# Block sums of tokens formed tile by tile during attention, and a new order for the hand-over to the first feed-forward pass

**Trace summary.** How to read it: one execution, slowest core, us unless ns; L and a number is a source line. 1 busy time by engine, 2 the same in 40 slices (tenths; PEclk the granted TensorE clock), 3 DMA queues, 4 the chain that set the end, 5 groups by cost and what they waited for, 6 DMA issues and landing times.

```text
span 1745.4 us, 20883 instructions
## 1 busy us (share of the span) xinstructions
PE 1671.2 (96%) x7672; PEld 1384.9 (79%) x7672; DVE 1108.3 (63%) x1604; ACT 631.6 (36%) x1141; POOL 521.4 (30%) x423
## 2 busy tenths in 40 slices
PE   6899999999598999999999999999999999999997
PEld 5788888887477787878888888878888888888886
DVE  7865677776746465555565686965555655554676
ACT  3223344445232332323235554423322323344550
POOL 3520455545634444444420110621111211110005
PEclk9999999999799999999999999999999999999999
DMA  7221467647233545444558866654444444477772
GB/s 280 109 84 42 163 197 226 217 166 263 84 107 125 208 143 172 139 163 153 186 172 314 280 204 194 223 173 168 137 141 141 133 145 157 163 258 257 227 242 97
DMA packets 148049, 307.65 MB, mean 176 GB/s; under 512 B 12528, under 2 KB 29040, under 8 KB 145136
## 3 DMA queue, kind: packets, MB, share of 16 engines
q1 hardware_dynamic: 147952, 306.38, 52.0%
HBM read 206.96 MB, written 99.36 MB: 176 GB/s over the span
## 4 chain that ended last, share of the span: by engine, by line
PE 84%; DVE 7%; DMA 4%; POOL 2%; issue 1%; ACT 1%; SPq 1%; DVEq 0%; POOLq 0%; ACTq 0%
PE ps L331 25%; PE ps L333 25%; PE ps L332 25%; PE ps L1862 3%; DMA res<-x_dram 2%; PE ps L1755 2%; PE ps L1807 2%; PE ps L1863 1%; DVE xc L1226 1%; PE ps L1808 1%; DVE slots L1226 1%; DMA x_dram<-x_tile 1%; DVE y_all L1670 1%; DVE norm_l_stats L1207 0%; DVE norm_x_stats L1207 0%
## 5 line engine op out<-in xcount | busy, mean ns | idle before, releaser
L1226 DVE TENSOR_TENSOR slots<-w_raw,slots 128x512 fp32r<-128x512 f32 x498 | 397.7, 820 | 259.3 <-ACT slots L1044 259.2
L331 PE MATMUL ps<-xc,slots 128*128 128x512 f32 x1208 | 479.5, 397 | 40.7 <-DVE xc L1226 21.7
L332 PE MATMUL ps<-xc,slots 128*128 128x512 f32 x1208 | 476.4, 394 | 0.0
L333 PE MATMUL ps<-xc,slots 128*128 128x512 f32 x1208 | 476.3, 394 | 0.0
L1044 ACT CAST slots<-w_raw 128x512 fp32r<-128x512 f32 x504 | 301.2, 620 | 481.5 <-PE ps L333 475.0
L331 PEld LDWEIGHTS ps<-xc,slots 128*128 128x128 f32 x1208 | 230.8, 191 | 92.1 <-DVE xc L1226 22.9
L333 PEld LDWEIGHTS ps<-xc,slots 128*128 128x128 f32 x1208 | 230.3, 191 | 49.0
L332 PEld LDWEIGHTS ps<-xc,slots 128*128 128x128 f32 x1208 | 231.1, 191 | 47.7
L331 PE MATMUL ps<-slots 128*128 128x512 f32 x572 | 222.9, 390 | 0.0
L332 PE MATMUL ps<-slots 128*128 128x512 f32 x572 | 222.8, 390 | 0.0
L333 PE MATMUL ps<-slots 128*128 128x512 f32 x572 | 222.8, 389 | 0.0
(11 more groups left out here) (175 smaller groups left out, 2417.5 us busy)
## 6 DMA issues: line engine op xcount, KB each, us to landing
w_raw<-hsp_dram SPq DMA_DIRECT2D x154, 256.0 KB, 3.9
hsp_dram<-hs SPq DMA_DIRECT2D x20, 1792.0 KB, 8.5
w_raw<-wffn SPq DMA_DIRECT2D x134, 256.0 KB, 3.7
w_raw<-wffn SPq DMA_DIRECT2D x64, 512.0 KB, 6.2
w_raw<-wdt_dram SPq DMA_DIRECT2D x88, 256.0 KB, 3.7
wgt_dram<-tt SPq DMA_DIRECT2D x21, 1024.0 KB, 8.3
w_raw<-wgt_dram SPq DMA_DIRECT2D x84, 256.0 KB, 2.7
wdt_dram<-tt SPq DMA_DIRECT2D x11, 1024.0 KB, 5.3
```

What stands on the lines that cost most here:

```text
L331: pe.matmul(dst, stat(HIGH), mov(HIGH), start=first, stop=False, skip_group_check=reread)
L332: pe.matmul(dst, stat(HIGH), mov(LOW), start=False, stop=False, skip_group_check=reread)
L333: return pe.matmul(dst, stat(LOW), mov(HIGH), start=False, stop=last, skip_group_check=reread)
L1226: return dve.tensor_tensor(dst, src, high.bitcast(F32), ALU.subtract)
```

**Starting point.**

| | us |
|---|---|
| median of 3 runs | 1748.77 (1746.2 to 1749.12) |
| profiled execution, own time | 1747.18 |
| its span | 1745.4 |
| TensorE matmul busy | 1671.2 (96%) |
| VectorE busy | 1108.3 (63%) |
| ScalarE busy | 631.6 (36%) |
| GpSimd busy | 521.4 (30%) |

**Computes.**

```python
def _L0_attn_ref(x, Wqkv, bqkv, Wo, bo):
        ...
        qkv = jnp.einsum('bsc,cf->bsf', x, Wqkv) + bqkv
        qkv = qkv.reshape(B, S, 3, d)
        q, k, v = (qkv[:, :, 0], qkv[:, :, 1], qkv[:, :, 2])
        scale = 1.0 / jnp.sqrt(jnp.float32(d)).astype(x.dtype)
        attn = jnp.einsum('bqd,bkd->bqk', q, k) * scale
        attn = jax.nn.softmax(attn, axis=-1)
        out = jnp.einsum('bqk,bkd->bqd', attn, v)
        return jnp.einsum('bqd,dc->bqc', out, Wo) + bo

    def _L0_ffn_ref(x, W_gate, W_up, W_down):
        ...
        xt = x.reshape(-1, x.shape[-1])
        up = xt @ W_up.T
        gate = jax.nn.silu(xt @ W_gate.T)
        y = gate * up @ W_down.T
        return y.reshape(out_shape)
    x = L0_attn_x
    x = x + _layernorm(_L0_attn_ref(_layernorm(x, axis=-1), L0_attn_Wqkv, L0_attn_bqkv, L0_attn_Wo, L0_attn_bo), axis=-1)
    x = x + _layernorm(_L0_ffn_ref(_layernorm(x, axis=-1), L0_ffn_W_gate, L0_ffn_W_up, L0_ffn_W_down), axis=-1)
    return x
```

**Change tried.**

- The token sums S1 to S4 of the first pass are formed on GpSimd for one tile of 128 tokens at a time in attention steps 9 to 12 (`first_sums`), stored to `xs_dram`, and loaded whole at the hand-over. VectorE and GpSimd make no sums of whole token blocks there any more.
- Around the hand-over: GpSimd forms the low parts of four weight slots instead of seven, VectorE those of the other three and of A11; the last four copies of probabilities, the splits and the work of the last two attention tiles stand in a new order; the residual rows of these two tiles have a buffer of their own, as have their results, and are loaded together.
- The weight sums of pair 1 are formed in attention, stored, and loaded back into `tt`; they were formed by GpSimd inside the head.
- A late tile is loaded in pair 2 of its cycle, as before; its row statistics are taken in pair 3 (before: 2), it is normed and transposed in pairs 4 and 5 (before: 3 and 4) and stored in pair 6 (before: 5).
- In the second pass, the LayerNorm steps of the first pass's last output block are spread over twice as many gate products.

```diff
@@ -143,7 +143,11 @@
 
 
 def pair_loads(p):
-    return 32 * (p // 2 + 1 + p % 2)
+    return 32 * ((KP + 1 - pair_buffer(p)) // 2 + p // 2 + 2 - p % 2)
+
+
+def sum_rank(p):
...
@@ -159,8 +163,11 @@
     return KP - 1 if p == MIXED else (p - 1) // 2
 
 
-def late_tile(p):
-    return (p - 2) // 4 if 2 <= p < 18 else None
+LATE_LOAD, LATE_STATS, LATE_NORM, LATE_MORE, LATE_STORE = 2, 3, 4, 5, 6
+
+
+def late_tile(p, stage):
+    return (p - stage) // 4 if (p - stage) % 4 == 0 and 0 <= p - stage < 4 * TPB else None
 def transformer_block(nc, x, xt, wqkv, bqk, bv, wo, bo, wffn, out):
...
@@ -201,12 +208,12 @@
 
     xc = [at(f"xc{i}", 16 * i, [2, KH, BLOCK], F32R) for i in range(7)]
     xc_raw = [at(f"xc_raw{i}", 16 * i + 8, [KH, BLOCK]) for i in range(7)]
-    s4_raw = at("s4_raw", 128, [KH, BLOCK])
     last_w = at("last_w", 0, [2 * KP, 2, BLOCK], F32R)
     last_res = at("last_res", 88, [TPB, C])
     y_all = at("y_all", 112, [4, TPB, BANK])
     e1 = [at("e1_even", 112, [BLOCK]), at("e1_odd", 126, [BLOCK])]
-    e1_first = at("e1_first", 136, [BLOCK])
+    e1_first = at("e1_first", 148, [BLOCK])
...
-    xt_tile = at("xt_tile", 148, [KC, P])
+    xt_tile = [at("xt_even", 188, [KC, P]), at("xt_odd", 148, [KC, P])]
+    xp_tile = at("xp_tile", 176, [2, KH, P])
+    s_tile = at("s_tile", 180, [4, KH, P])
     tt = at("tt", 152, [4, BLOCK])
     w_raw = at("w_raw", 160, [RING, BLOCK])
     slots = at("slots", 176, [SLOTS, 2, BLOCK], F32R)
...
                 sp.wait_ge(xq_evicted, 2 * u + g + 1)
                 b = u // TPB
                 sp.dma_start(xq_dram[b // 2, b % 2, g, :, :, cols(u % TPB)], tile).then_inc(xq_stored, 16)
 
-            def load_xc(P_, slot, block, g, dst=None):
-                sp.dma_start((xc_raw[slot] if dst is None else dst)[:],
-                             xq_dram[P_, block, g]).then_inc(xc_loaded[slot], 16)
+            def load_xc(P_, slot, block, g):
+                sp.dma_start(xc_raw[slot][:], xq_dram[P_, block, g]).then_inc(xc_loaded[slot], 16)
+
+            def load_first_sum(slot):
+                sp.dma_start(xc_raw[slot][:], xs_dram[(S1, S2, S3, S4).index(slot)]).then_inc(xc_loaded[slot], 16)
+
+            def load_partner(i):
+                sp.wait_ge(xs_done, 4 * i)
+                sp.wait_ge(xq_stored, 32 * (i + 1))
+                for g in range(2):
+                    sp.dma_start(xp_tile[:, g, :, :], xq_dram[0, 0, g, :, :, cols(i)]).then_inc(xp_loaded, 16)
+
+            def store_first_sums(i):
+                sp.wait_ge(xs_done, 4 * i + 4)
+                for j in range(4):
+                    sp.dma_start(xs_dram[j, :, :, cols(i)], s_tile[:, j, :, :]).then_inc(xs_stored, 16)
 
             load_residual(0)
             load_wd(0)
...
@@ -508,7 +538,6 @@
             for t in range(2, TILES):
                 if t == TILES - 1:
                     sp.wait_ge(q_low, TILES)
-                    sp.wait_ge(xq_stored, 32 * (LNT - 1))
                     load_xc(0, A11, 0, 0)
                     sp.wait_ge(s_ready, 4 * TILES)
                     load_xc(0, A12, 0, 1)
...
@@ -519,25 +548,41 @@
                         load_wd(t)
                 if t == KP + 1:
                     load_rest()
+                    load_pair(1, pair_buffer(0))
+                if t == KP + 2:
+                    store_sums(1)
                     load_pair(0)
+                if t >= 4:
+                    for g in range(2):
+                        store_xq(t - 4, g, xt_tile[t % 2][:, KH * g:KH * g + KH, :])
+                if t == 2 * TPB:
+                    load_partner(0)
+                if 2 * TPB < t <= 3 * TPB:
+                    store_first_sums(t - 2 * TPB - 1)
+                    if t < 3 * TPB:
+                        load_partner(t - 2 * TPB)
+                if t == TILES - 1:
+                    sp.wait_ge(pt_ready, 4 * TILES)
+                    sp.dma_start(x_last[:], x[(TILES - 2) * P:TILES * P, :].rearrange(
+                        "(i p) c -> p i c", i=2)).then_inc(x_res_loaded, 16)
+                    sp.wait_ge(xs_stored, 64 * TPB)
+                    sp.wait_ge(pv_ready, TILES)
+                    load_first_sum(S1)
+                    load_first_sum(S3)
+                    load_first_sum(S2)
+                store_x1(t - 2)
+                if t < TILES - 1:
+                    next_residual(t - 2)
                 if t == KP + 3:
                     store_sums(0)
                     store_rest_sum()
-                if t >= 4:
-                    for g in range(2):
-                        store_xq(t - 4, g, xt_tile[:, KH * g:KH * g + KH, :])
-                if t == TILES - 1:
-                    load_xc(0, S4, 0, 1, s4_raw)
-                    sp.wait_ge(w_low, SLOTS)
-                    sp.wait_ge(wrt_stored, 16)
-                    load_pair(1)
-                store_x1(t - 2)
-                next_residual(t - 2)
-            sp.wait_ge(pv_ready, TILES)
-            load_xc(0, S2, 1, 0)
-            load_xc(0, S3, 0, 0)
-            store_x1(TILES - 2)
-            next_residual(TILES - 2)
+            sp.wait_ge(w_low, SLOTS)
+            sp.wait_ge(wgt_stored, 48)
+            load_pair(1)
+            sp.wait_ge(a_copied, HALF * TILES)
+            load_first_sum(S4)
+            sp.wait_ge(w_low, pair_last(0, 0, T_OF) + 1)
+            sp.dma_start(tt[:], wgt_dram[:, 1, :, :].rearrange("q p n -> p q n")).then_inc(t1_loaded, 16)
 
...
@@ -599,20 +644,22 @@
                 if p + 2 < PAIRS:
                     sp.wait_ge(w_low, pair_last(0, p, range(PRODS)) + 1)
                     load_pair(p + 2)
-                if p + 1 < PAIRS:
+                if p == 0:
+                    sp.wait_ge(x1_stored, 16 * (TILES - 2))
+                    store_x1(TILES - 2)
+                    store_x1(TILES - 1)
+                elif p + 1 < PAIRS:
                     store_sums(p + 1)
-                if p == 0:
-                    store_x1(TILES - 1)
-                if late_tile(p) is not None:
-                    i = late_tile(p)
-                    if p % 4 == 2:
-                        if i == 0:
-                            sp.wait_ge(x1_stored, 16 * TILES)
-                        sp.wait_ge(xq_stored, 32 * (LNT + i))
-                        load_late(i)
-                    if p % 4 == 1:
-                        for g in range(2):
-                            store_xq(LNT + i, g, res[:, 1, cols(g, BLOCK)].rearrange("p (k t) -> p k t", k=KH))
+                i = late_tile(p, LATE_STORE)
+                if i is not None:
+                    for g in range(2):
+                        store_xq(LNT + i, g, res[:, 1, cols(g, BLOCK)].rearrange("p (k t) -> p k t", k=KH))
+                i = late_tile(p, LATE_LOAD)
+                if i is not None:
+                    if i == 0:
+                        sp.wait_ge(x1_stored, 16 * TILES)
...
                                    ALU.subtract).then_inc(t_ready, 1)
-                pool.wait_ge(t_ready, 4 * p + 1)
+                pool.wait_ge(t_ready, 4 * n + 1)
                 pool.tensor_tensor(tt[:, TT2, :], w_raw[:, raw + Q22, :], tt[:, TT1, :],
                                    ALU.subtract).then_inc(t_ready, 1)
-                if p > 0:
+                if p > 1:
                     pool.wait_ge(w_low, pair_alloc(0, p - 1, 5) + 1)
-                pool.wait_ge(t_ready, 4 * p + 3)
+                pool.wait_ge(t_ready, 4 * n + 3)
                 pool.tensor_tensor(tt[:, TT4, :], w_raw[:, raw + Q21, :], tt[:, TT2, :],
                                    ALU.subtract).then_inc(t_ready, 1)
+
+            def first_sums(i):
+                xt = xt_tile[(TPB + i) % 2]
+                a21, a22 = xt[:, 0:KH, :], xt[:, KH:KC, :]
+                pool.wait_ge(xq_evicted, 2 * (TPB + i) + 2)
+                pool.wait_ge(xp_loaded, 32 * i + 32)
+                if i > 0:
+                    pool.wait_ge(xs_stored, 64 * i)
...
+                pool.tensor_tensor(s_tile[:, 1, :, :], s_tile[:, 0, :, :], xp_tile[:, 0, :, :],
+                                   ALU.subtract).then_inc(xs_done, 1)
+                pool.wait_ge(xs_done, 4 * i + 3)
+                pool.tensor_tensor(s_tile[:, 3, :, :], xp_tile[:, 1, :, :], s_tile[:, 1, :, :],
+                                   ALU.subtract).then_inc(xs_done, 1)
 
             def pool_low(n):
                 pool.wait_ge(w_high, n + 1)
                 pool.tensor_tensor(operand(n, LOW), source(n), operand(n, HIGH).bitcast(F32),
                                    ALU.subtract).then_inc(w_low, 1)
 
-            def first_low(h):
-                wait_xc_high(pool, 0, A11, h)
-                pool.tensor_tensor(piece(xc[A11], h, LOW), piece(xc_raw[A11], h), piece(xc[A11], h, HIGH).bitcast(F32),
-                                   ALU.subtract).then_inc(a11_low, 1)
-
             def attend(t):
+                if t == TILES - 1:
+                    for n in range(POOL_LOWS):
+                        pool_low(n)
```

(213 more changed lines are left out.)

127 lines of the change are left out of this document (76 added, 51 removed).

**Estimate beforehand.** TensorE, busy for 96% of the span, was taken to set the end nearly everywhere. Late tiles 14.8 + 6 and hand-over 15 + 4 us made 40 us, so 1709 us, 8 times in 10 between 1698 and 1725.

**After the run.** Change in run time: -2.6%.

The kernel takes 1703.13 us (median of 4, 1700.55 to 1705.14) against 1747.65 us before in the same session (1746.2 to 1749.12). The ratio is 0.9744, with a 95% interval from 0.9727 to 0.9762: faster by 2.6%. The profiled execution has a span of 1700.2 us, before 1745.4.

What follows compares the result with a forecast made beforehand.

Steps and rivals of the forecast that it cites:

- Where the time could come from: Whole kernel: TensorE, 96% busy, sets the end; only its waits (21.7 and 14.8 us) and clock lost behind them can be won.
- The late tiles: First pass: a load a whole pair, about 20 us, before its statistics removes all 14.8 us of waits, plus 6 us clock.
- The clock's share: Behind the four late-tile waits: clock 0.84 for 10 us, about 1.6 us each, so some 6 us more come back.
- The hand-over: Attention to first pass: 15 of 21.7 us of waits won and 4 us of clock, VectorE staying nearly as full as TensorE.
- The term for the waits: At the hand-over: 15 of TensorE's 21.7 us of waits for low parts of token operands would be won.
- the longest piece of waiting: At the hand-over: in the longest of three pieces of TensorE's waiting, GpSimd is the busy one, 9.53 of 14.4 us.
- The speed of the splits: At the hand-over: VectorE's splits run at 3.3 us for 128x1024 beside GpSimd's sums; some 6 us of slowing goes away.
- The added work in attention: Four attention tiles: four small sums in each fit in GpSimd's idle time; no cost was counted.
- The way it might have been slower: Head or last attention tiles: new loads, ScalarE's order, late x buffers make 45 us of waits, near 1755 us; slower: 0.02.

**Why the prediction was right in its total and wrong in some of its parts.**

The prediction said 1709 us (1698 to 1725) and faster; 1703.13 us were measured, a ratio of 0.9744 (0.9727 to 0.9762). The main cause of the gain is that TensorE no longer waits for VectorE at two places. One is the late tiles, the four token tiles that are normed while the first feed-forward pass runs: 21 us, shown by putting their old order back. The other is the hand-over from attention to that pass: 24.9 us by the two traces, of which kernels with the moved sums cut account for 10 to 14 us; that the rest is the new order follows by subtraction alone. Point by point:

- **Where the time could come from.** The prediction took TensorE as the bound nearly everywhere (96% busy) and looked only at its waits in the touched stretch, 21.7 us at the hand-over and 14.8 us at four late tiles, and at the clock behind them. That was right, though it left out attention itself (below): after the change neither group of waits is left, TensorE is 98% busy, and its busy time for the same 7672 matmuls fell by 12.9 us. A granted clock of 0.84 over 10 us is a mix of the two levels, 2.4 and 1.2 GHz; right behind the hand-over's wait of 8.8 us it read 0.50 for 3.6 us. The low values stood behind TensorE's waits of 3 to 10 us, and the clock rose again once TensorE had worked on. The Trainium skill's page "TensorE: Matmul & The Clock Gate" (Part 1: The HAM clock gate) has the same two levels and says that the array's clock halves when it has been idle; the traces agree, with 0.68 to 0.85 behind the late waits of before and 1.00 from 500 us on in the first pass after.
- **The late tiles.** It said that the statistics of a late tile need not wait once they stand a pair (about 20 us) behind the tile's load, and counted 14.8 us of waits and 6 us of clock, 21 us. With the late order alone put back, the changed kernel took 1724.37 us, 21 us more, and TensorE's waits there were 14.2 us again. The mechanism was right, and so were the waits. The clock's share was put too low: it came from one row, 0.84 over 10 us behind the first of four waits, and behind the third the row reads 0.68; with the old order back the same matmuls took 8.2 us longer. Between pairs 1 and 20 the two traces differ by 25.8 us. The load itself is no faster (9.3 us after, 10.7 us before); it is hidden.
- **The hand-over (from attention to the first pass).** It counted 15 of the 21.7 us of waits and 4 us of clock, 19 us, because VectorE would stay nearly as full as TensorE. Measured: 24.9 us from the x1 store of attention tile 12 to pair 1, 21.1 us of idle time of TensorE and 3.8 us of clock. The term for the waits was too small by 6 us. VectorE did stay full (83% to 89% between 440 and 470 us), and yet TensorE waited only once between 431 and 485 us, for 1.6 us. Two things go with that. The splits had been slowed more than it counted (next point). And the order mattered: with the token sums cut to a column in the kernel before, only 8.0 us were won (ratio 0.9955, 0.994 to 0.997), and with the weight sums of pair 1 cut as well 10.4 us (0.9947, 0.993 to 0.9963). By the traces that is 11.7 us of the 24.9, and at most 14.3 us, as the load added for this trial made a wait of 2.6 us of its own. By subtraction, 11 to 15 us come with the new order, in which the norm and the x1 sum of the last attention tiles run behind the splits, and the residual rows of both have buffers of their own. Which of these moves brings how much was not tried. The prediction also called the stretch from 462 to 476 us, in which GpSimd is busy, the longest piece of waiting. The wait in it is 8.8 us, shorter than the 10.0 us ahead of it, and with all these sums cut TensorE still waited 6.6 us at this place, behind the last attention tile.
- **The speed of the splits.** It expected the splits to fall back from 3.3 us once GpSimd made no sums beside them. They fell to 1.2 us for 128x1024. It counted some 6 us for the slowing; before the change 8 of these splits took 19.1 us from 430 to 500 us, which is 9.4 us more than at 1.2 us each. The Trainium skill's page "SBUF — State Buffer" (Who interferes with whom) says that a VectorE instruction with two inputs from SBUF contends with a GpSimd instruction that reads SBUF. The traces agree: the same subtraction took 3.4 us while GpSimd ran one of its own, and 1.2 us in 14 places where it did not.
- **The added work in attention: this step failed.** The prediction held that four small sums in each of four attention steps fit in GpSimd's idle time, and gave them no cost. They cost 10.3 us by tile 12, 6.6 us of it idle time of TensorE and 3.7 us clock: steps of 16.8 us became 20.1 us on average. GpSimd was indeed only 60% to 80% busy. But it stands in a loop with VectorE (root, sums, root, norm, x1 sum, statistics, root), and 5.3 us of sums between two of its roots of a variance stretched that loop from at most 16.8 us, the step before, to 19.0 us. A second path of nearly the same length ran through the DMA queue, where the stores of the sums stood ahead of the store of x1 and so of the residual load. With the sums cut to one column in three of the four steps the kernel took 1705.41 us, with only the queue's order changed 1706.58 us, no gain in either; with the sums put behind the x1 sum on GpSimd and their stores behind the residual load, 1696.08 us (ratio 0.9707, 0.9689 to 0.9726). So most of the loss comes from the places of the work and not from its amount, and the queue's new order won nothing without GpSimd's; GpSimd's alone was not tried. 4.2 us of the loss stayed and were not taken apart.
- **What it left out.** 4.9 us lie behind pair 20 of the first pass, where a wait of 2.9 us at the start of the second pass's work and the slower clock around it are gone. The traces show this together with the LayerNorm steps that the change spreads over twice as many products; that it is their effect is likely, and was not tried.
- **The sum.** Counted: 21 + 19 = 40 us. Measured: 25.8 + 24.9 + 4.9 - 10.3 = 45.2 us. The total came close by luck: a missed cost of 10.3 us stood against missed gains of 4.8, 5.9 and 4.9 us.
- **The way it might have been slower.** New waits in the last attention tiles were named as the strongest risk, at 45 us. Losses of this kind did come, in attention steps 9 to 12 and once before the last tile (2.6 us on `o_sum`), the steps at less than a quarter of that. One of their two paths, a residual load held back by a late store of x1, is close to the late x buffers that it named.

**What to carry to other kernels.**

Idle time of an engine says whether work fits by amount; whether it fits in its place is read from the loop that the engine closes with others: add up one turn, root to root, and compare it with the step of the engine that sets the pace. New work goes behind the result that others wait for, into the gap in which the engine itself waits, and its transfers behind those that the next step needs. When taking one suspect away brings nothing, a second path of the same length may hide it; change both before both are dismissed.

**What the runs showed of the hardware.**

- A store of 512 KB (x1) took 2.7 us from issue to landing with the queue free, 5.0 us behind four stores of 256 KB that had been issued just ahead, and up to 7.7 us behind larger traffic. On a path that goes store, then load, such a transfer is priced by what is issued ahead of it.
- The issue of these four stores alone took 5.8 us of the queue's time in one attention step (0.7 to 2.1 us each) and 2.6 to 4.8 us in the three others, against about 0.3 us for a lone store of x1. As the kernel lays them out they move runs of 512 bytes, and the page counts 161,665 packets after and 148,049 before.
- VectorE and GpSimd, both subtracting operands from SBUF, took 3.4 us each for 128x1024 side by side. VectorE alone takes 1.2 us, and GpSimd's x1 sum of the same size 2.4 us; side by side they take nearly the sum of the two.
